# The experts' second layer with W2 stationary instead of the hidden activations

**Profiler page.** One profiled execution on the slowest core, in us unless ns is written; L12 is line 12 of the kernel. 1 busy time (PEld: TensorE's weight loads), 2 busy tenths in 40 slices (PEclk: granted clock), 3 DMA queues, 4 the chain that ended last, 5 costly groups with the idle time before them and its releaser, 6 DMA issues.

```text
span 258.6 us, 3667 instructions; the slowest of 8 cores (256.3 to 258.6 us)
## 1 busy us (share of the span) xinstructions
PE 174.2 (67%) x1034; PEld 150.4 (58%) x1034; DVE 205.1 (79%) x374; ACT 154.8 (60%) x434; POOL 142.6 (55%) x145
## 2 busy tenths in 40 slices
PE   0780006042523981559999999889995399999993
PEld 0550005032411870438878788678984289999993
DVE  2465898999999999867789999999968580459952
ACT  2369898469898584362757978695415157333330
POOL 5100748359675752603298799969568402465551
PEclk9996555757575597557999999999999659999998
DMA  6918993993966029920244813502000002232200
GB/s 146 267 72 175 236 325 16 307 361 96 267 206 186 0 88 230 279 73 5 82 153 124 299 51 88 119 27 20 4 0 0 0 0 66 61 62 60 58 10 22
DMA packets 13685, 30.02 MB, mean 116 GB/s; under 512 B 3632, under 2 KB 8416, under 8 KB 13664
## 3 DMA queue, kind: packets, MB, share of 16 engines
q1 hardware_dynamic: 12624, 28.78, 39.2%
q10 hardware_dynamic: 1040, 1.01, 1.4%
HBM read 29.35 MB, written 0.43 MB: 115 GB/s over the span
## 4 chain that ended last, share of the span: by engine, by line
DVE 23%; issue 20%; PE 19%; POOL 18%; DMA 11%; ACT 6%; POOLq 1%; ACTq 0%; DVEq 0%
POOL S L486 11%; DVE e L959 9%; PE f L567 5%; PE y_sum L541 5%; POOL Bt L446 4%; DMA Ct<-bc_rows 3%; DMA Bt<-bc_rows 3%; POOL Ct L457 3%; DMA wmod_sb<-in_wmod 2%; DMA GR<-gate_rows 2%; ACT e L728 2%; PE f L564 2%; DVE DD L953 2%; DVE X2n L1010 1%; DVE HID L1053 1%
## 5 line engine op out<-in xcount | busy, mean ns | idle before, releaser
L541 PE MATMUL y_sum<-Ct,y_order 128*128 128x64 f32 (+1 forms) x212 | 47.6, 379 | 48.1 <-DVE Ct L971 48.1
L728 ACT ACTIVATE e<-CC,absA 128x128 f32<-128x128 f32 x218 | 66.0, 355 | 19.4 <-DVE Ct L971 16.6
L541 PEld LDWEIGHTS y_sum<-Ct,y_order 128*128 128x128 f32 x212 | 37.9, 227 | 54.7 <-DVE Ct L971 29.2
L959 DVE TENSOR_TENSOR_SCAN e<-DD,e 128x774 f32<-128x774 f32 (+1 forms) x34 | 63.8, 1878 | 0.3
L457 POOL TENSOR_TENSOR Ct<-Ct,IV 128x384 f32<-128x384 f32 (+1 forms) x40 | 42.2, 1057 | 36.1 <-ACT IV L744 34.5
L486 POOL TENSOR_TENSOR S<-S,GR 128x512 f32<-128x512 f32 x32 | 41.4, 1296 | 37.2 <-ACT S L795 28.4
L446 POOL TENSOR_TENSOR Bt<-Bt,U 128x384 f32<-128x384 f32 (+1 forms) x39 | 41.1, 1056 | 18.2 <-DMA Bt<-bc_rows 18.2
L567 PE MATMUL f<-h2T,WE 128*128 128x256 f32 x144 | 40.4, 406 | 0.0
L567 PEld LDWEIGHTS f<-h2T,WE 128*128 128x128 f32 x144 | 26.6, 206 | 2.5
L795 ACT ACTIVATE S<-f,WE 128x256 f32<-128x256 f32 x36 | 15.0, 472 | 21.5 <-PE f L561 21.5
L744 ACT ACTIVATE IV<-CC,negA 128x256 f32<-128x256 f32 x58 | 26.5, 496 | 0.5 <-ACT gT L773 0.5
(11 more groups left out here) (186 smaller groups left out, 304.2 us busy)
## 6 DMA issues: line engine op xcount, KB each, us to landing
WE<-in_wexp SPq DMA_DIRECT2D x18, 386.0 KB, 8.2
Bt<-bc_rows SPq DMA_DIRECT2D x6, 768.0 KB, 9.7
Ct<-bc_rows SPq DMA_DIRECT2D x6, 768.0 KB, 12.9
Bt<-bc_rows SPq DMA_DIRECT2D x4, 896.0 KB, 6.8
Ct<-bc_rows SPq DMA_DIRECT2D x4, 896.0 KB, 7.7
GR<-gate_rows SPq DMA_DIRECT2D x26, 128.0 KB, 3.5
GR<-gate_rows ACTq DMA_DIRECT2D x4, 128.0 KB, 5.9
cs<-in_consts SPq DMA_DIRECT2D x1, 336.0 KB, 5.5
```

The source lines that it names most:

```text
L541: last = mm(YSA[:, cols], y_order[:, :], Ct[step % CRING][:, j * TB + cols.start:j * TB + cols.stop], start=first and j == 0, stop=False, ...
L728: last = A(eb(i)[:, j * SEG + 1:(j + 1) * SEG].rearrange("p (t w) -> p t w", w=2), c, ACT.Exp, scale=absA[:, n0 + j:n0 + j + 1])
L959: own(V.tensor_tensor_scan(e, DD[i % 2][:, 0:n * SEG], e, 0.0, ALU.subtract, ALU.min))
```

**Starting point.**

- time, median of 3 (lowest, highest): 262.86 us (260.41, 265.7)
- the profiled execution: its time, its span: 260.43 us, 258.6 us
- busy share of the span: PE, DVE, ACT, POOL: 67%, 79%, 60%, 55%
- 105 to 180 us (scans beside experts), of 75.00: PE, DVE busy; granted clock: 67.42, 66.90; 0.90
- 230 to 252 us (experts alone), of 22.00: PE, DVE, POOL busy; granted clock: 22.00, 18.84, 12.08; 1.00
- the second layer's matmuls (line 584): 288 records for 36 experts, 38.40 us

**Reference program.**

```python
h = _layernorm(x) * (1 + ca) + sa
x = x + ga * attn(h)                       # projection, conv, scan over 512 steps, layernorm
h = _layernorm(x) * (1 + cb) + sb
gates = softmax of the top 2 of 16 logits  # (tokens, 16)
for e in range(16):                        # H = 256
    g = silu(h @ W1[e] + b1[e]) * (h @ W11[e] + b11[e])
    y = y + (g @ W2[e] + b2[e]) * gates[:, e, None]
z = silu(h @ Ws1 + bs1) * (h @ Ws11 + bs11) @ Ws2 + bs2   # 512 wide
x = x + gb * (y + z)                       # gb: one value a channel
```

**Patch.** W2 becomes the stationary operand and HID the moving one, 256 tokens at a time: two matmuls per expert where there were four, and the accumulator has channels on partitions. b2 is turned in the same way. bs2 is no longer added by matmuls but, as a value for each partition, together with the multiplication by gb, which needs gb as a column (`gbc`). TensorE then transposes the result, and VectorE adds X2. The first half's `fin` moves from before the second half's experts to behind the third of them.

```diff
@@ -183,9 +183,8 @@
         items += r
     items += [("h1", NE), ("h1", NE + 1), ("h11", NE), ("h11", NE + 1), ("mid4", 1), ("act1", NE), ("act1", NE + 1), ("mid5", 1)]
     items += [("hi", e) for e in range(13, NE)]
-    items += [("fin", 0)]
     for y in range(NE, NB * NE):
-        items += second_half(y)
+        items += second_half(y) + [("fin", 0)] * (y == NE + 2)
     items += [("fin", 1)]
     return items
 
...
@@ -528,9 +528,9 @@
             steps(1)
             pe.wait_ge(s("ld_m2"), 16)
             pe.wait_ge(s("hT_ready"), 3)
-            for m, src in enumerate((3, 4)):
+            for m, src in enumerate((3, 4, 5)):
                 mm(MODC_PS[:, m:m + 1], wmod_sb[:, src * D:(src + 1) * D], sct[:, 0:1], start=True, stop=True)
-            for m, src in enumerate((2, 5)):
+            for m, src in enumerate((2,)):
                 last = mm(MODR_PS[:, m * D:(m + 1) * D], sct[:, :], wmod_sb[:, src * D:(src + 1) * D], start=True, stop=True)
             last.then_inc(s("modr_ps"), 1)
             pe.wait_ge(s("order_ready"), 1)
...
@@ -569,21 +569,13 @@
 
             def second(x):
                 b, e = divmod(x, NE)
-                if e == 0:
-                    for j in range(BT):
-                        mm(YACC[b][:, j * D:(j + 1) * D], col(BS2).broadcast_to([P, P]), ident, start=b > 0 and j == 0,
-                           stop=False, skip_group_check=True)
                 if e == SHARED:
                     pe.wait_ge(s("gT_ready"), b + 1)
-                    for j in range(BT):
-                        mm(YACC[b][:, j * D:(j + 1) * D], gT[b][:, j * P:(j + 1) * P], b2_sb[:, :], start=False, stop=False,
-                           skip_group_check=True)
+                    mm(YACC[b], b2_sb[:, :], gT[b][:, :], start=False, stop=False, skip_group_check=True)
                 pe.wait_ge(s("hid_done"), x + 1)
                 for m in range(MH):
-                    for j in range(BT):
-                        last = mm(YACC[b][:, j * D:(j + 1) * D], HID[x % 2][:, m * TB + j * P:m * TB + (j + 1) * P],
-                                  W[e][:, 2 * H + m * D:2 * H + (m + 1) * D], start=False,
-                                  stop=e == NE - 1 and m == MH - 1, skip_group_check=True)
+                    last = mm(YACC[b], W[e][:, 2 * H + m * D:2 * H + (m + 1) * D], HID[x % 2][:, m * TB:(m + 1) * TB],
+                              start=b > 0 and e == 0 and m == 0, stop=e == NE - 1 and m == MH - 1, skip_group_check=True)
                 last.then_inc(s("second_done"), 1)
 
             for what, i in items:
...
@@ -664,6 +656,12 @@
                     first_layer(h11_bank(i), i, H).then_inc(s("h11_ps"), 1)
                 elif what == "second":
                     second(i)
+                elif what == "fin":
+                    pe.wait_ge(s("fy_ready"), i + 1)
+                    for j in range(BT):
+                        cols = slice(j * P, (j + 1) * P)
+                        last = tr(FIN_PS[i][:, cols], fy[:, cols], ident)
+                    last.then_inc(s("fin_ps"), 1)
 
 
         @block.scalar
...
@@ -833,9 +831,16 @@
             def guards():
                 dve.wait_ge(s("modr_ps"), 1)
                 dve.wait_ge(s("ld_c2"), 32)
-                own(V.tensor_copy(mc[:, 2:4], MODC_PS))
-                own(V.tensor_copy(gab[:, :], MODR_PS[:, 0:2 * D]))
-                own.wait()
+                own(V.tensor_copy(mc[:, 2:4], MODC_PS[:, 0:2]))
+                own(V.tensor_copy(gbc[:, :], MODC_PS[:, 2:3]))
+                own(V.tensor_copy(gab[:, :], MODR_PS[:, 0:D]))
+                own.wait()
+                own(V.tensor_scalar(gbs[:, :], gbc[:, :], 0.0, 2.0, ALU.is_ge, ALU.mult))
+                own(V.scalar_tensor_tensor(out=gbc[:, :], in0=gbc[:, :], scalar=-1.0, in1=gbc[:, :], op0=ALU.mult, op1=ALU.max))
+                own.wait()
+                own(V.tensor_scalar(gbc[:, :], gbc[:, :], 0.25, None, ALU.max))
+                own.wait()
+                own(V.scalar_tensor_tensor(out=gbc[:, :], in0=gbs[:, :], scalar=-1.0, in1=gbc[:, :], op0=ALU.add, op1=ALU.mult))
                 own(V.tensor_scalar(CB, CB, 1.0, None, ALU.add))
                 own(V.scalar_tensor_tensor(out=mag[:, :], in0=gab[:, :], scalar=-1.0, in1=gab[:, :], op0=ALU.mult, op1=ALU.max))
                 own(V.tensor_scalar(sgn[:, :], gab[:, :], 0.0, 2.0, ALU.is_ge, ALU.mult))
...
@@ -1066,10 +1071,9 @@
                                         brows[layer][LOW:KB, :].bitcast(F32), ALU.subtract).then_inc(s("brows_ready"), 1)
                 elif what == "fin":
                     dve.wait_ge(s("second_done"), NE * (i + 1))
-                    own(V.tensor_tensor(tiles(fy[:, :]), tiles(YACC[i]), gab[:, D:2 * D].unsqueeze(1).broadcast_to([P, BT, D]),
-                                        ALU.mult))
-                    own.wait()
-                    V.tensor_tensor(blk(X2, i), fy[:, :], blk(X2, i), ALU.add).then_inc(s("out_ready"), 1)
+                    V.tensor_scalar(fy[:, :], YACC[i], col(BS2), gbc[:, :], ALU.add, ALU.mult).then_inc(s("fy_ready"), 1)
+                    dve.wait_ge(s("fin_ps"), i + 1)
+                    V.tensor_tensor(blk(X2, i), FIN_PS[i], blk(X2, i), ALU.add).then_inc(s("out_ready"), 1)
 
 
 # ---- launch: a sequence of the batch per core; the host only lays data out ----
```

More of the change, by code:

```diff
@@ L228, in build @@
         SA, CA, SB, CB, SAB = (mc[:, i:i + 1] for i in range(5))
-        gab, sgn, mag = sb("gab", 2 * D), sb("sgn", 2 * D), sb("mag", 2 * D)
+        gab, sgn, mag = sb("gab", D), sb("sgn", D), sb("mag", D)
         gg, gbias = sb("gg", D), sb("gbias", D)
@@ L253, in build @@
         HID = [sb(f"HID{i}", MH * TB) for i in range(2)]
-        fy = sb("fy", TB)
+        fy, gbc, gbs = sb("fy", TB), sb("gbc", 1), sb("gbs", 1)
         y_order = sb("y_order", P)
@@ L272, in build @@
         HT_PS, XC_PS, Z_PS = F[0], [F[1], F[2]], YSA
-        MOD_PS, MODR_PS, MODC_PS = EB[0][:, 0:512], F[0], F[0][:, 2 * D:2 * D + 2]
+        MOD_PS, MODR_PS, MODC_PS = EB[0][:, 0:512], F[0], F[0][:, 2 * D:2 * D + 3]
         DT_PS = [EB[1][:, 0:TB], YSA[:, 0:TB]]
@@ L282, in build @@
         YACC = [YSA[:, TB:2 * TB], EB[1][:, 512:512 + TB]]
+        FIN_PS = [YSA[:, 0:TB], EB[1][:, 512 + TB:512 + 2 * TB]]
         def eb(u):
@@ L308, in build @@
             bcols_ready bsel_ready brows_ps bhi_ready brows_ready
-            bias_in b0_ps ub0_done h2H_ready h2L_ready hi_ready lo_ready lod_ready""".split()
+            bias_in fy_ready fin_ps b0_ps ub0_done h2H_ready h2L_ready hi_ready lo_ready lod_ready""".split()
         sems = {n: sem(n) for n in names}
```

**Forecast.** The prediction took VectorE as busy 67 of 75 us in the scans, and TensorE and VectorE both without idle time in the second half's experts. Terms -0.4, -0.4, +0.3, +0.6 gave +0.1 us: 262.8 us, between 260.0 and 264.8.

**Effect.** The kernel now needs 0.86% more time.

The changed kernel took 265.12 us in the median of 22 runs (261.49 to 269.96), the kernel before 262.22 us (259.67 to 279.16, 22 runs). The ratio is 1.0086, with a 95% interval of 1.0050 to 1.0122: slower, by less than 1% and yet clear of the noise. The profiled execution took 265.3 us with a span of 263.5 us.

The account below looks back on a forecast made before the run.

Parts of the forecast that it names:

- TensorE's cost in the second layer goes by columns: Where the change acts, TensorE's time is columns streamed, not matmuls issued: eight 128-column records 0.89 us, four 256-column ones 0.87.
- the sum of +0.1 us: Whole kernel: -0.4 us weight operands, -0.4 Bs2, +0.3 first transposes, +0.6 end; no measurable change.
- Fewer weight operands: Second layer: two fewer per expert save some 0.02 us, 0.7 over 36 experts if all on the path; -0.4 counted.
- The rival: Second layer: TensorE's 128-column form costs more than records show, 0.2 us an expert, 7 us, 256 us; over 2% faster 0.04.
- the eight experts with W1 remainders: Second half: VectorE, without a gap at 1.56 plus 0.78 us per expert, would hold a faster TensorE at once.
- The matmuls for the bias Bs2: Each half: four records of about 0.11 us leave, saving up to 0.4 us each; -0.4 us in the sum.
- the first transposes: First half's finish, moved into the second half: two transposes cost TensorE about 0.3 us; VectorE has room.
- The guards are even: Guards: half of five 256-wide operations traded for five one-column ones and two waits, about even.
- The end is 0.4 to 0.7 us longer: After the last second layer: two transposes between fy and the addition, estimated 0.4 to 0.7 us with handover; +0.6 counted.

**Why the prediction was wrong.**

The forecast was no measurable change, 262.8 us within 260.0 to 264.8. Measured were 265.12 us and a ratio of 1.0086 that excludes 1. That TensorE's cost in the second layer goes by columns was read rightly. For a single core the sum was 0.4 us too low: +0.1 us forecast, +0.5 in the stages that all cores share.

**The step that failed** is the one taken without being written: the sum of +0.1 us, worked out on one core, was carried over as the change of the time. The time is that of the slowest of eight cores, and in this kernel that is often a core whose TensorE clock failed to rise from 1.2 to 2.4 GHz near 90 us. Such a core needs 23.6 us for a stage that takes others 17.9, because the state sums of the first half, at half clock, are then what the first attention output waits for. The eight spans of the one profile before (256.3 to 258.6 us) held no such core, and the spread of its three times, 260.41 to 265.7 us, was taken for noise. In later runs half of the executions of the kernel before (20 of 40) held a core over 260.5 us, and these took 262 us or more.

**The main cause of the measured slowdown** is these cores, and with them the state of TensorE's clock near 90 us. Over 260.5 us, late from here on, were 36 of 216 cores of the changed kernel and 31 of 320 before, and the slowest core was at 262.95 us in the mean, against 260.40. With 14 matmuls without use added to both kernels in the ten microseconds ahead of the sums, 1 core of 192 was over 260.5 us, and the slowest cores took 258.54 us with the change and 258.92 without, a difference of -0.4 us with a standard error of 0.5: the slowdown of 2.55 us goes when the missed rise is taken away.

How it is made up is less clear. Executions with a late core are more frequent (22 of 27 against 20 of 40), which makes some 1.1 us of the 2.55. The rest is that executions of either kind are longer: 263.62 against 262.13 us with a late core, 260.00 against 258.67 without. The shared stages explain 0.5 us of that; no profile accounts for the other 0.9 us, and the longer executions weren't seen when the changed kernel was run again (262.02 us with a late core, 261.98 for the kernel before on the same chip).

The Trainium skill's page "TensorE: Matmul & The Clock Gate", Part 1, says that the clock is throttled unless activity releases it, and that the gate's own timekeeping doesn't start with the kernel, so that one kernel differs from run to run. The traces agree: the rise came anywhere from 88.1 to 95.9 us, or not before 114. The same section puts the price of a ramp below 1% of a typical kernel; here a rise missed in the middle of the kernel cost 5.7 us of 257, 2.2%, and the measurement decides.

**What stays open** is why more cores of the changed kernel were late. Ahead of the stage the kernels differ by 0.16 us of guards (small operations of VectorE on the gate values); with those alone 8 of 96 cores were late, no more than before; and the 40 cores of the first five profiles followed one relation between the place of the clock's moments in the program and the loss. Yet the kernels with the new second layer hold a late core more often: 32 of 38 executions (the changed kernel, the one without the transposes, the one with the old guards), against 27 of 52 with the old second layer (the kernel before, the one with the guards alone). Chance would do that in some 2 of 1000 cases, if executions are independent. How a part that runs after the stage could do it was not shown. A delay of up to 1.4 us in ScalarE's DMA issues between 120 and 130 us, described at the end, was seen only with the new second layer; one late core (265.7 us) had it besides the missed rise. It may be part of the unexplained length, and no run took it away.

The terms of the forecast, one by one:

- *Fewer weight operands are worth 0.02 us an expert.* 0.89 to 0.86 us in the chain and 2.33 to 2.29 us from expert to expert: 0.03 to 0.04 us. The rival, 0.2 us an expert by the length of the group's record (1.06 us for eight records), was wrong: that length fell only to 1.02 us when half of the instructions went, as records overlap the next group.
- *In the eight experts with W1 remainders VectorE would hold a faster TensorE.* It did not: those experts too fell from 2.33 to 2.29 us. VectorE's remainder shortened from 1.56 to 1.51 us to the next issue. Operations without a gap were taken for a limit of their own. (That VectorE has no idle time holds for those eight experts only; from 230 to 252 us it was busy for 18.84 of 22 us.)
- *The matmuls for the bias Bs2, gone from each half, give up to 0.4 us, the first transposes cost 0.3.* The experts' stage of the second half as a whole fell by 0.20 us. Leaving out the first half's transposes gave 0.13 us, so they were less than half of the forecast. Without them the first four of the stage's 15 steps, beside which the Bs2 matmuls had run, took 8.4 us as before, and the later eleven fell by 0.4 us: no saving on Bs2 is seen there. This term and the next are why the sum was too low.
- *The guards are even.* +0.16 us, also in the kernel with the new guards and nothing else.
- *The end is 0.4 to 0.7 us longer.* 0.62 us: 0.46 for the transposes, 0.12 for fy with two column operands, the rest handover. With the transposes left out it was 0.50 us shorter.

**What to carry to other kernels.**

On a metric that takes the slowest of several cores, look for a state that a core is in only sometimes before adding up microseconds: compare the spans and clocks of all cores, and look in the kernel for what makes two clusters of times. Here a burst of matmuls followed a stretch in which TensorE was mostly idle (2.08 us busy of nine), something waited for the burst, and its clock differed from core to core and from run to run; 14 matmuls without use before the burst took nearly all late cores away. A float32 product with the same number of streamed columns cost nearly the same in half as many matmuls of 256 columns instead of 128 (0.03 to 0.04 us less of 0.89), and turning its output cost at the end (0.6 us) about what the narrower form had cost over 18 experts.

**What the runs showed of the hardware.**

- With 128 or 256 columns a float32 matmul cost by its columns: 2 x 256 columns took 0.86 us with W2 stationary, and 4 x 128 columns 0.89 us with HID stationary, at the full clock.
- TensorE can be 100% busy at half clock without a rise: 8.00 us of 8.00 between 92 and 100 us at a granted clock of 0.50. Most of these were sums with 64 columns a matmul (38 of 48 records from 88 to 100 us), each with a weight load of its own. They took 0.213 us a record from start to start; an estimate by columns alone, from 0.86 us for four records of 256 columns at the full clock, would be 0.11 us at half clock.
- An operation of VectorE with two column operands (fy, 128x256 out of PSUM) took 0.56 us, against 0.44 for the product with a row.
- One of four DMA issues on ScalarE's queue sometimes took 1.3 to 1.84 us instead of 0.45, and delayed that core's next exponentials. Of the kernel without the turning, core 2:

```profile
122.08 3.19 ACTq L348 DMA_DIRECT2D GR<-gate_rows  x4
125.36 0.95 ACT L720 ACTIVATE e<-CC,absA 128x128 f32<-128x128 f32 x3 [2.70 <-issue]
```

  Scan 24 to scan 25 then took 7.0 us, and 6.7 to 7.5 us on the cores that had it, against 5.4 to 6.4 us on all others. It was seen on 6 of 32 cores in profiles with the new second layer and on none of 24 with the old one; what it comes from was not tried.
